# The 64-row context block as row-half pairs, scores in three PSUM banks, and the expert picks moved into a later body

**Profiler page.** One profiled execution on the slowest core, in us unless ns is written; L12 is line 12 of the kernel. 1 busy time (PEld: TensorE's weight loads), 2 busy tenths in 40 slices (PEclk: granted clock), 3 DMA queues, 4 the chain that ended last, 5 costly groups with the idle time before them and its releaser, 6 DMA issues.

```text
span 782.8 us, 23092 instructions
## 1 busy us (share of the span) xinstructions
PE 684.6 (87%) x7980; PEld 574.2 (73%) x7981; DVE 534.7 (68%) x1226; ACT 454.8 (58%) x772; POOL 494.8 (63%) x584
## 2 busy tenths in 40 slices
PE   6747799999999999999999998751999999999994
PEld 2225688788787878878787887540888898888993
DVE  5963687877887797788779778633555565555552
ACT  1545878687776867777777777520433434344441
POOL 3125556786788678778868877853265656556565
PEclk9998899999999999999999999885999999999998
DMA  9901001111111111111111111015255555554550
GB/s 250 305 30 43 28 17 50 48 44 52 55 54 42 48 48 41 55 55 54 42 41 54 42 55 55 28 42 188 49 83 87 94 89 92 90 95 76 84 90 1
DMA packets 41676, 54.69 MB, mean 70 GB/s; under 512 B 6320, under 2 KB 36016, under 8 KB 41648
## 3 DMA queue, kind: packets, MB, share of 16 engines
q1 hardware_dynamic: 26176, 35.90, 15.7%
q0 software_dynamic: 14384, 17.33, 12.8%
q10 hardware_dynamic: 1088, 1.08, 0.4%
HBM read 30.36 MB, written 25.76 MB: 72 GB/s over the span
## 4 chain that ended last, share of the span: by engine, by line
PE 48%; DVE 16%; issue 13%; POOL 7%; ACT 6%; DMA 5%; SPq 4%; POOLq 1%; DVEq 0%; ACTq 0%
PE ps L1319 39%; DVE pt_s L1072 4%; DVE sm L1150 3%; PE ps L1380 3%; POOL prob L729 2%; PE ps L1401 2%; DVE picks L1213 2%; ACT x2n L936 2%; PE ps L439 2%; DMA pt_s<-in_wo 2%; POOL rows_dram L785 2%; DMA out_x<-pt_s,token_of 1%; POOL out_x L413 1%; DVE q_s L1072 1%; DVE x_sb L1171 1%
## 5 line engine op out<-in xcount | busy, mean ns | idle before, releaser
L413 POOL DMA_INDIRECT out_x<-pt_s,token_of x78 | 125.4, 1608 | 31.6 <-issue 30.9
L492 ACT ACTIVATE q_s<-ps 128x512 f32<-128x512 f32 x78 | 46.6, 598 | 133.1 <-PE ps L1319 132.4
L565 DVE TENSOR_TENSOR ot_s<-q_s,ot_s 128x512 f16<-128x512 f32 x78 | 54.0, 693 | 85.9 <-ACT ot_s L496 59.5
L1319 PE MATMUL ps<-q_s,ffnw 128*128 128x256 f16 x936 | 109.9, 275 | 0.0
L1319 PE MATMUL ps<-ffnw,ot_s 128*128 x936 | 108.7, 273 | 0.2 <-issue 0.2
L729 POOL TENSOR_TENSOR prob<-prob,mx 128x1168 f32<-128x1168 f32 x64 | 77.7, 1235 | 36.1 <-DVE mx L1143 35.8
L1319 PEld LDWEIGHTS ps<-ffnw,ot_s 128*128 128x128 f16 x936 | 90.2, 98 | 13.4 <-issue 2.0
L1319 PEld LDWEIGHTS ps<-q_s,ffnw 128*128 x936 | 90.6, 99 | 10.9 <-issue 0.5
L1319 PE MATMUL ps<-xt_s,wq_s 128*128 128x256 f16 x768 | 91.9, 282 | 6.4 <-DVE q_s L1072 4.5
L1319 PEld LDWEIGHTS ps<-xt_s,wq_s 128*128 128x128 f16 x768 | 77.4, 101 | 18.3 <-DVE q_s L1072 4.7
L1319 PE MATMUL ps<-wo_s,ot_s 128*128 128x256 f16 x768 | 89.2, 273 | 1.9 <-DVE ot_s L1072 1.9
(11 more groups left out here) (179 smaller groups left out, 1283.8 us busy)
## 6 DMA issues: line engine op xcount, KB each, us to landing
prob<-rows_dram SPq DMA_DIRECT2D x39, 264.0 KB
wstage<-in_ffn_w SPq DMA_DIRECT2D x16, 512.0 KB, 3.5
x_sb<-in_x SPq DMA_DIRECT2D x4, 1024.0 KB, 12.8
out_x<-x_sb SPq DMA_DIRECT2D x16, 256.0 KB, 2.2
out_x<-pt_s,token_of POOLq DMA_INDIRECT x78
rows_dram<-wstage ACTq DMA_DIRECT2D x4, 264.0 KB
rows_dram<-wstage SPq DMA_DIRECT2D x4, 264.0 KB
pt_s<-in_wq SPq DMA_DIRECT2D x2, 512.0 KB, 4.5
```

The costliest lines, as they stand in the source:

```text
L413: pool.indirect_dma_start(out_rows, bass.IndirectOffsetOnAxis(ap=token_of[:, j % UNROLL, c:c + 1], axis=0), y_sb[:, j % UNROLL, c, :], Non ...
L492: act.activation(h32[:, half, :], h_ps(j, half), ACT.Silu, scale=1 / WSCALE).then_inc(silu_done, 1)
L565: dve.tensor_tensor(hs[:, j % 2, 1, 2 * half:2 * half + 2, :].rearrange("p f n -> p (f n)"), h32[:, half, :], hs[:, j % 2, 0, 2 * half:2 * ...
L1319: last = pe.matmul(o, lhs(a, n), rhs(c, n), start=(i == 0), stop=(i == len(steps) - 1))
```

**Timings so far.**

| what | value |
|---|---|
| time, median of 3 (lowest to highest) | 783.86 us (783.06 to 788.45) |
| profiled execution: time, span | 784.63 us, 782.8 us |
| busy share of the span: PE, DVE, ACT, POOL | 87%, 68%, 58%, 63% |
| 12 bodies, from the first `PE ps L1401 x24` of the chain at 126.01 us to the one at 455.78 us | 27.48 us each |
| first read of an expert tile in the chain (`DMA prob<-rows_dram`) | 543.65 us |
| granted TensorE clock, mean | 0.967 |

**Task.**

```python
k_in = org_ctx @ Wk + _lora(org_ctx, k_down, k_up, k_alpha)      # org_ctx: 73 x 192
v_in = org_ctx @ Wv + _lora(org_ctx, v_down, v_up, v_alpha)
out = _attention(q_in, k_in, v_in)                               # softmax over 73 keys
out = out + IPA_SCALE * _attention(q_in, ipa_ctx @ Wk_ipa, ipa_ctx @ Wv_ipa)   # over 4 keys
x = x + out @ Wo + bo + _lora(out, o_down, o_up, o_alpha)
router_logits = jnp.einsum('bsd,de->bse', layernorm(x), gate_w)
top_logits, top_idx = jax.lax.top_k(router_logits, TOP_K)        # 2 of 8, then softmax of the two
h = jax.nn.silu(jnp.einsum('bsd,edf->ebsf', layernorm(x), w1)); y = jnp.einsum('ebsf,efd->ebsd', h, w2)
out = x + jnp.einsum('ebsd,bse->bsd', y, combine)
```

**Modification.** The second block of the context and of the weights for keys and values, 64 rows that were filled up with zeros to 128, is laid out in two halves of the partitions: the rows 0 to 63 hold one half of the output columns (even pairs of heads for keys, columns 0 to 511 for values) and the rows 64 to 127 the other. The context's part of each batch is copied to both halves by two small DMAs for each body. The scores go to three banks in place of four, and keys, values, queries and transposes get other banks. On TensorE both halves of the keys are made in one place, and both halves of the values before the first transpose. The choice of experts and the placement of batch b-2 now stand at the head of body b on DVE, POOL and ACT, `rank` between the two halves of the projection, and the router ahead of the second product with the values. The second body of every engine's loop stands by itself.

```diff
 (TensorE)
+            def key_products(w, m, out, ctx, rest):
+                for half in (0, 1):
+                    o = (2 * m + half) * P
+                    for i, (a, c) in enumerate(THREE):
+                        pe.matmul(out[half], w[:, a, o:o + P], ctx(c), start=(i == 0), stop=False)
+                for i, (a, c) in enumerate(THREE):
+                    for half in (0, 1):
+                        last_of[0] = pe.matmul(
+                            out[half], w[half * CDR:half * CDR + CDR, a, ID + m * P:ID + m * P + P], rest(c, half),
+                            start=False, stop=(i == 2))
+            def value_products(w, out, ctx, rest):
+                for half in (0, 1):
+                    for i, (a, c) in enumerate(THREE):
+                        pe.matmul(out[half], ctx(a), w[:, c, half * 512:half * 512 + 512], start=(i == 0), stop=False)
+                for i, (a, c) in enumerate(THREE):
+                    for half in (0, 1):
+                        last_of[0] = pe.matmul(out[half], rest(a, half), w[half * CDR:half * CDR + CDR, c, ID:CW],
+                                               start=False, stop=(i == 2))
...
             def body(b, first, last):
-                if not first:
-                    pe.wait_ge(slots, b)
                 scores(b, 0)
...
                     project(b - 1, 0)
+                if not (isinstance(b, int) and b < 2):
+                    rank(b - 2)
                 scores(b, 1)
...
-                    pe.wait_ge(q_split, 4 * b + 5)
+                pe.wait_ge(s_copied, 2 * b + 2)
+                if not last:
                     queries(b + 1, 3)
-                    pe.wait_ge(q_split, 4 * b + 6)
...
-                new_values(b, 0)
-                pe.wait_ge(s_copied, 2 * b + 2)
+                new_values(b)
+                if not first:
+                    pe.wait_ge(x1_done, b)
                 transpose_probs(b, 0)
+                if not last:
+                    pe.wait_ge(q_split, 4 * b + 5)
                 transpose_probs(b, 1)
                 if not last:
+                    pe.wait_ge(q_split, 4 * b + 6)
+                transpose_probs(b, 2)
+                if not last:
                     pe.wait_ge(q_split, 4 * b + 7)
-                new_values(b, 1)
-                transpose_probs(b, 2)
                 transpose_probs(b, 3)
                 if not last:
-                    new_keys(b + 1, 0)
-                pe.wait_ge(v_split, 2 * b + 1)
+                    pe.wait_ge(q_split, 4 * b + 8)
+                    pe.wait_ge(v_split, 2 * b + 1)
+                    new_keys(b + 1)
+                pe.wait_ge(v_split, 2 * b + 2)
                 transpose_probs(b, 4)
                 pe.wait_ge(pt_split, 8 * b + 1)
                 transpose_probs(b, 5)
-                if not last:
-                    pe.wait_ge(q_split, 4 * b + 8)
-                    new_keys(b + 1, 1)
-                pe.wait_ge(v_split, 2 * b + 2)
                 if not first:
+                    pe.wait_ge(pt_split, 8 * b + 2)
                     transpose_2(b - 1)
...
-                if not first:
-                    router(b - 1)
...
                 for k in range(4):
                     pe.wait_ge(pt_split, 8 * b + 5 + k)
-                    if k in (1, 2) and not last:
-                        pe.wait_ge(k_split, 2 * b + 2 + k)
+                    if k == 1 and not first:
+                        pe.wait_ge(slots, b)
+                        router(b - 1)
                     attend(b, k)
-                    if k == 1 and not first:
-                        rank(b - 1)
 (POOL)
             def body(b):
-                if settled:
-                    scatter(b - 2)
+                if routed:
+                    router_gap(b - 2)
+                    weigh_picks(b - 2)
                 shift(b, 0)
-                if settled:
-                    scatter_pick(1)
+                if routed:
+                    scatter(b - 2, 0)
                 shift(b, 1)
                 normalise(b, 0)
                 if not first:
                     rstd_2(b - 1)
                 normalise(b, 1)
+                if routed:
+                    scatter(b - 2, 1)
...
                 if not first:
-                    router_gap(b - 1)
                     row_low(b - 1)
-                    weigh_picks(b - 1)
 (DVE)
             def body(b, first, last):
+                routed = not (isinstance(b, int) and b < 2)
+                if routed:
+                    chain = pick_experts(b - 2)
                 maxima(b, 0)
                 if not last:
                     xt(b + 1)
+                if routed:
+                    place_rows(b - 2, chain)
                 maxima(b, 1)
...
                 v(b, 0)
-                pt(b, 0)
-                pt(b, 1)
                 v(b, 1)
-                pt(b, 2)
-                pt(b, 3)
+                for k in range(4):
+                    pt(b, k)
                 if not last:
                     k_(b + 1, 0)
-                pt(b, 4)
-                pt(b, 5)
-                if not last:
                     k_(b + 1, 1)
-                pt(b, 6)
-                pt(b, 7)
-                if not first:
-                    chain = pick_experts(b - 1)
-                ot(b, 0)
-                if not first:
-                    place_rows(b - 1, chain)
-                for k in range(1, 4):
+                for k in range(4, 8):
+                    pt(b, k)
+                for k in range(4):
                     ot(b, k)
```

More of the change, by code:

```diff
@@ L281, in build, with job_width, job_loaded, dst_flat @@
         out_rows = out.rearrange("b n d -> (b n) d")
-        def job_parts(j):
-            if j in ("q", "o"):
[L286 to L290, removed]
+        def job_width(j):
+            return 2048 if j in ("q", "o") else CW
+        def job_loaded(n):
+            return 16 * sum(JOB_DMAS[jobs[i]] for i in range(n + 1) if i % SLOTS == n % SLOTS)
+        def dst_flat(j, part):
+            if j in ("q", "o"):
+                return job_dst[j][:, part].rearrange("p k n -> p (k n)")
+            return job_dst[j][:, part, :]
+        def halves_of(j, rows):
+            if j in ("v", "vi"):
+                return [rows[:, half * 512:half * 512 + 512] for half in (0, 1)]
+            view = rows.rearrange("p (m two n) -> p two m n", two=2, n=P)
+            return [view[:, half] for half in (0, 1)]
         xg_words = prob[:].rearrange("p t n -> p (t n)").bitcast(I32)[:, 0:UNROLL * SUB * ROW // 2].rearrange(
@@ L317, in probs_bank, with keys_bank, scores_place, probs_of @@
         def probs_bank(k):
-            return ps[:, (0, 1, 2, 3, 7, 0, 1, 2)[k], :]
+            return ps[:, (5, 6, 7, 4, 2, 5, 7, 0)[k], :]
         def queries_bank(k):
-            return ps[:, (6, 7, 4, 6)[k], :]
-        def keys_bank(k):
-            return ps[:, 5 + k, :]
+            return ps[:, (6, 7, 4, 0)[k], :]
+        def keys_bank(k, b):
+            return ps[:, (5, 1)[k] if isinstance(b, int) and b == 0 else k, :]
         def values_bank(k):
-            return ps[:, (7, 4)[k], :]
-        def scores_bank(half, m):
-            return ps[:, 2 * half + m // 4, m % 4 * CTX:(m % 4 + 1) * CTX]
+            return ps[:, 1 + k, :]
+        PAIR_BANKS = ((0, 1), (0, 1), (0, 1), (0, 2), (0, 2), (0, 2), (1, 2), (1, 2))
+        def scores_place(half, m):
+            bank = PAIR_BANKS[m][half]
+            used = sum(b == bank for pair in PAIR_BANKS[0:m] for b in pair)
+            return bank, used
+        def scores_bank(half, m):
+            bank, n = scores_place(half, m)
+            return ps[:, bank, n * CTX:(n + 1) * CTX]
+        def probs_of(t, h):
+            bank, n = scores_place(h % 2, h // 2)
+            slot = bank * 5 + n if n < 5 else 15
+            return prob[:, t, slot * CTX:(slot + 1) * CTX]
         def heads_bank(k):
-            return ps[:, 4 + k, :]
-        x_bank, x2_bank, out_bank, router_bank, rank_bank = (ps[:, n, :] for n in (4, 4, 5, 3, 3))
+            return ps[:, (4, 6, 5, 7)[k], :]
+        x_bank, x2_bank, out_bank, router_bank, rank_bank = (ps[:, n, :] for n in (4, 6, 5, 3, 3))
         def h_ps(t, j):
@@ L616, in load_job @@
                     sp.dma_start(stage[slot][:, 0:ID], job_src[j][0:P, :]).then_inc(pst_in[slot], 16)
-                    sp.dma_start(stage[slot][0:CDR, ID:2 * ID], job_src[j][P:CD, :]).then_inc(pst_in[slot], 16)
+                    for half, piece in enumerate(halves_of(j, job_src[j][P:CD, :])):
+                        rows = stage[slot][half * CDR:half * CDR + CDR, ID:CW]
+                        if j in ("k", "ki"):
+                            rows = rows.rearrange("p (m n) -> p m n", n=P)
+                        sp.dma_start(rows, piece).then_inc(pst_in[slot], 16)
             def load_x(c):
@@ L630, in _ @@
             load_x(1)
-            for kk, rows in enumerate((P, CDR)):
```

(148 more changed lines are left out.)

117 lines of the change are left out of this document (69 added, 48 removed).

**Estimate beforehand.** TensorE set the pace before; the prediction expected waits for DVE, behind a later softmax through POOL, to return 2 of 2.6 us saved a body. That left 8 us, prologue and end offsetting at about 2 us: 776 us, 762 to 787.

**Effect.** The edit hardly moved the run time (-0.42%).

The changed kernel takes 781.23 us (median of 17 runs, 777.75 to 785.39) beside 784.45 us (17 runs) of the kernel before: ratio 0.9958, 95% interval 0.9939 to 0.9976. That is 3.2 us, a gain that is there but small.

The account below looks back on a forecast made before the run.

Parts of the forecast that it names:

- a gain of 0.6 us in each body of the loop: Loop bodies: 2.6 us saved on TensorE, 2 us of it expected back as waits, leaving 0.6 us a body, 8 us in all.
- Matmuls saved: TensorE, keys and values: two 64-row halves run at once, saving about 0.4 us on keys and 0.7 us on values a body.
- The values' step: TensorE's value matmuls: one quarter of 2 x 1.49 us goes, 0.7 us a body.
- The keys' step: TensorE's key matmuls: half of 2 x 0.96 us is second block, and about 0.4 us a body goes.
- TensorE's two waits of before: TensorE's idle time for DVE, 0.61 us ahead of the second values and 0.85 us ahead of the rank, was to go.
- The softmax's round through POOL gets late: POOL's first subtraction, 4.45 us after the scores, about 0.9 us later; second sums from 13.5 to about 14.5 us.
- The picks on DVE: Choice of experts, now ahead of the softmax's maxima on DVE: about 1.7 us, estimated round its 0.98 us row.
- 2 us of the 2.6 us saved a body come back as waits: TensorE waits for DVE ahead of the keys, the last transpose and the first product, 2 us a body.
- dense row of DVE: After the late second sums, DVE's queries, values, probabilities and keys follow densely and TensorE waits for them.
- The prologue 2 us less, the end 2 us more: Outside the loop: smaller prologue products give about 2 us; placement of batch 14 costs about 2 us at the end.
- 38 us over 14 bodies: Loop: near 38 us saved from 2.6 us a body, if TensorE stays the limit, which the prediction doubted.

**Why the prediction was right or wrong.**

The prediction was 776 us, 8 us less than before; measured are 781.2 us, 3.2 us less. The sign holds, and so do the places of the new waits: TensorE loses two old waits and gets others ahead of the keys, the last transposes and the first product. But the forecast was a gain of 0.6 us in each body of the loop, and there the gain is nothing: 27.50 us in the body read beside 27.48 before. Two steps failed. The matmuls of the keys were put at 0.4 us less and take 0.57 us more. And the waits that come back were put down to a softmax that gets late, where most of them come from the late word that the keys are done, for which the prediction had no term.

**The main cause.** What takes the gain away is the late word of the keys, 1.34 us late in the body read (the word is the semaphore update that tells ACT that the matmuls are done). The change makes POOL issue the second pick's scatter (the rows of a batch to the second of their two experts, two indirect DMAs of about 1 us each) at the time at which TensorE makes the keys. In the bodies that have it ACT starts on the finished keys 1.34 us after the last key matmul's end by the record (308.84 to 310.18), though it is idle, and DVE and TensorE wait behind it; the updates of the keys' semaphore in the trace are 1.25 to 1.52 us late in all 13 of them. In the second body, which has no scatter (and no picks and rank either), ACT starts 0.03 us after the end, and the body takes 25.48 us, not 27.50. With only this scatter moved behind the next operation of POOL, the word comes 0.04 us after the end, a body takes 26.31 us, and the kernel 763.9 us: 17.3 us less than the changed kernel, of which 13 bodies of 1.19 us make 15.5. What makes up the other 0.8 us between these bodies and the second one is not taken apart.

**Matmuls saved, 0.7 us on the values and 0.4 us on the keys.** The values' step was near (2.61 to 2.15 us, 0.46 saved). The keys' step was wrong in sign: 1.60 us before, 2.17 after. The halves do run as pairs, but the code goes from 128-row matmuls to pairs and back for each group of six, and six 128-row matmuls of 73 columns that took 0.20 us (0.80 / 4) take 0.31 (307.21 to 307.52). By the starts of single matmuls in the trace, the one behind such a change starts about 0.13 us after the one ahead of it, and 128-row matmuls in a row lie 0.03 to 0.04 us apart. Grouped by kind the same 48 take 1.53 us, so even then only 0.07 of the 0.4 us are saved. In sum the two lost 0.11 us where 1.1 us of savings were forecast.
The Trainium skill's page "TensorEngine Tiling (Array Packing)", section "Key Properties", says that a change of the tiling mode drains the engine; the trace agrees, 2.17 us with seven switches beside 1.53 with one.

**TensorE's two waits of before, 0.61 us ahead of the second half of the values and 0.85 us ahead of the rank, go.** They did.

**The softmax's round through POOL gets late, 0.9 us at the first subtraction and 1 us at the second sums.** Too large: 0.25 us and 0.48 us. The picks on DVE were taken at about 1.7 us; at the head they take 0.89 us (290.29 to 291.18), because the 0.98 us operation in them falls to 0.19 us there. And the late sums weren't what held the body: with the second pick's scatter moved they start 14.02 us after the scores as in the changed kernel, and the body is 1.19 us shorter. With the first pick's scatter moved the second subtraction came 1.3 us sooner, and the sums came no earlier.

**2 us of the 2.6 us saved a body come back as waits ahead of the keys, the last transposes and the first product.** The places were right, 0.29 + 0.42 + 0.48 us in the body shown. That is 1.19 us and not 2, but there was also less to lose: 1.46 us of old waits and 0.46 us on the values, less the 0.57 us that the keys lost, is 1.35 us. The 0.16 us that these rows leave do not show in the body's length. The wait of 0.29 us, for DVE's values, is of the kind that was foretold, and it stays when the scatter is moved. The other two, 0.90 us, go with the move: they are no dense row of DVE, which sits idle for 1.38 us there, waiting for the keys from ACT. Of the two failed steps the late word is the one that decides here: with the keys grouped, and so 0.64 us shorter, and the scatter left beside them, a body took 27.55 us, as the word came 1.66 us after the scatter's second issue, and 1.59 us after it in the changed kernel.

**The prologue 2 us less, the end 2 us more.** From the last body's scores to the first transposes of the experts it took 60.8 us before and 61.0 after, so the end cost 0.2. The first body's scores begin at 70.5 us, not 71.5, but this says little: in the two kernels that differ from the changed one only in where a scatter stands in later bodies, they begin at 68.2 and 67.1 us. What is firm of the measured gain is the second body, 27.43 us before and 25.48 after; the first one took 28.49 and 27.77. Of the 13 bodies behind them one took 29.10 us in the profiled execution, with 3.4 us of it at a granted clock of 0.50 (1.2 GHz).

The prediction's 38 us over 14 bodies is a slip, as 14 x 2.6 is 36; its time does not rest on it.

**What the trace of before held.** There the first pick's scatter stood beside the first scores. In a body with a scatter ACT began on them 0.54 us after their end (scores 319.56 + 1.03 = 320.59, ACT at 321.13), and in the second body, which has none, 0.05 us after (99.95 + 1.03 = 100.98, ACT at 101.03):

```profile
99.95 1.03 PE L1380 MATMUL ps<-k_s,q_s 64*128 64x77 f16 x48
...
101.03 1.26 ACT L914 ACTIVATE prob<-ps 128x616 f32<-128x616 f32 x2 [0.37 <-PE ps L1380]
...
320.50 1.04 POOL L785 DMA_INDIRECT rows_dram<-row_words,slot_i  x1 [0.49 <-issue]
...
321.13 1.26 ACT L914 ACTIVATE prob<-ps 128x616 f32<-128x616 f32 x2 [0.87 <-PE ps L1380]
```

The delay cost nothing there: the second body without scatter and those with it all take about 27.4 us. So the row was there, and the change carried the delay to a place where it counts.

**What to carry to other kernels.**

Compare the recorded end of a producer with the start of an idle consumer: a gap of a microsecond with nobody at work is a row to read. Here moving one scatter was worth 17.3 us, and shorter keys were worth nothing until it was moved. Where GpSimd issues indirect DMAs, look at what TensorE finishes in that time, and put the issue beside work whose word nobody waits for; a body that lacks the issue (here the second) is a free experiment. Keep 64-row pairs together when the products are short: with 73 columns, switching for every six matmuls cost more than the pairing gave.

**What the runs showed of the hardware that was not expected.**

- TensorE's signals can come late while GpSimd issues indirect DMAs. In the changed kernel the keys (1.34 us) and the eight transposes after them are told late, as the updates of their semaphores in the trace, bunched at 310.15, 310.21 and 310.27 us, show. The ends of matmuls in the trace are modelled, so the products themselves could have been late; but the two groups of transposes end 0.44 us apart by the record and are told 0.06 us apart, which speaks for held signals. With the first pick's scatter moved, so that the second pick's came 1.4 us later, it is the transposes of x2n (1.23 us). Beside other work it doesn't show: in the changed kernel the first pick's scatter, issued at 296.30 and 297.64, stands beside the projection and the queries, and ACT starts on the first queries 0.03 us after their end. Why some products are hit and others not isn't settled; that the scatter's place decides is shown by the runs, how it holds the signal is not.
- A tiny operation of VectorE can last as long as one of GpSimd. The product for the placement (`picked`, 128 x 32) took 181 ns by the median before and 1,828 ns in the changed kernel, where it stands beside POOL's subtraction; the comparison for the picks went the other way, 970 to 192 ns, as POOL's subtraction for the row's low part (344.00 to 345.16 us before) no longer stands beside it. The page "SBUF — State Buffer" of the Trainium skill, section "Who interferes with whom", says that a DVE instruction with two SBUF inputs contends with a GpSimd instruction that reads SBUF; these numbers agree. It cost little here: ACT's copy of the second scores ends at 295.67 us (295.44 + 0.23), and DVE's maxima of them start at 295.80.
